# One transformer layer on eight cores: order of the row loads, place of a weights wait, and who casts Wq

## The chip, the cores and the metric

The kernel runs on all 8 cores of one Trainium2 chip. Each core computes one of the 8 batch elements of x, with the same program and the same weights; the cores exchange nothing. The metric is device time in microseconds, that of the slowest core. Cores 0 to 3 are on one die, cores 4 to 7 on the other.

## The reference

For each batch element x (2048 rows, 1024 columns, float32) the reference computes attention with one head and a causal mask, and then a feed-forward with int8 weights:

```
n  = layernorm(x)
K, Q, V = n @ Wk, n @ Wq, n @ Wv
x1 = x + softmax(causal(Q @ K.T / 32)) @ V
m  = layernorm(x1)
s  = max(max|m| of the row, 1e-6) / 127
y  = x1 + (round(m / s) @ weight_q.T) * s * weight_scale + bias
```

## The kernel before

**Work and stages.** The rows are 16 tiles of 128 (NT = 16), the 1024 columns 8 chunks of 128 (KC = 8). TensorE takes bf16 operands, and a *group* is 8 matmuls of 128x512 that add up in one PSUM bank. K is never formed: the scores are n (Wq Wk^T) n^T, so the kernel first makes Wm from the two weights (16 groups "m", two column halves of 8), then queries QT from Wm and the transposed rows xnT (groups "q", by blocks of 4 row tiles), and scores of QT against xnT.

1. *Weights.* SP loads 8 chunks `wl` (a chunk of Wq and half of the chunk of Wk, 768 KB each) and 4 pieces `wr` (the rest of Wk), then tile 0 and tiles 1 to 3 of x. For each chunk ScalarE casts Wq's 1024 columns to bf16 (line 825, semaphore s_wq) and VectorE casts 512 columns of Wk (line 617, s_wk). TensorE takes the first 8 groups chunk by chunk (lines 428 to 432), each round waiting for both casts, and then six groups of the second half (lines 434 to 439).
2. *First rows.* Tiles 0 to 3 are normalised on VectorE (statistics at lines 595 and 598, rstd on ScalarE at lines 817 and 820, the scaling at line 607) and transposed on TensorE (line 404), with the last two m groups, 14 and 15, between the transposes (lines 440 to 445). ScalarE copies the transposes of tiles 0 to 2 into xnT (line 834), VectorE that of tile 3 (line 639). Then come 8 query groups (line 453).
3. *V and the other rows.* GpSimd loads Wv, with a cast to bf16, once s_wk stands at 12 (line 352). Tiles 4 to 15 are normalised in the same way, but transposed by DMA (line 296), into xnT from one of three buffers `xnbuf`. Six buffers `xbuf` hold rows of x. TensorE takes two V groups per tile (lines 454 to 466), with 8 query groups after tile 13. ScalarE copies each V group out of PSUM, and its order is written out by hand: after the two copies of tile t comes rstd of tile t + 6 (lines 855 to 858). VectorE's order is statistics of t + 1, then scaling of t (lines 645 to 648).
4. *Attention and feed-forward.* The feed-forward's weights `wqt` go into the memory of Wv, so GpSimd loads them, with a cast from int8, when all V groups are done (lines 356 to 358). TensorE waits for them ahead of a loop over 16 tiles (line 556). A turn i of the loop has the scores of tile i (lines 494 and 500), the attention of tile i - 2 (line 510), four late query groups in turns 0 to 3 (line 476), and the feed-forward of tile i - 4 (line 530). Softmax, residual, second normalisation and quantising are spread over VectorE, ScalarE and GpSimd. The softmax's result and the quantised rows are transposed by DMA on SP (lines 331 and 316).

**What sets the order around the change.** Each engine runs its program in order and waits on semaphores. SP's order is a queue: for t from 4 to 15 it holds the load of tile t + 2, a wait for the scaled tile t, and the transpose of tile t (lines 292 to 298). A load of tile t of 6 or more waits until tile t - 6 is scaled, because it takes that tile's buffer:

```
for t in range(NT0, NT):
    if t + 2 < NT:
        load_rows(t + 2)
    sy.wait_ge(sem["s_xn"], t + 1)
    sy.dma_start_transpose(
```

Ahead of this loop SP waits for the sixth chunk of Wv and loads tiles 4 and 5 (lines 289 to 291). The scaling of tile t of 7 or more waits for the transpose of tile t - 3 to have landed (line 606). The transposes of TensorE wait for the scaled tile, and from tile 2 on for ScalarE's copy of the tile two before (lines 397 to 402).

## Time and profile before

| what | value |
|---|---|
| time, median of 3 runs | 356.29 us (356.07 to 356.37) |
| the profiled execution's own time | 356.99 us |
| its span, from the first to the last instruction of the slowest core (core 5) | 355.2 us |
| TensorE busy | 326.5 us, 92% |
| VectorE busy | 192.2 us, 54% |
| ScalarE busy | 126.1 us, 36% |
| GpSimd busy | 78.2 us, 22% |
| chain that ended last | TensorE 70%, DMA 15%, VectorE 6% |
| moved by DMA | 50.47 MB, 142 GB/s on average |

The profile takes one execution, and its own time is 1.8 us more than its span, for what lies around the first and the last instruction. Times in a trace are microseconds from the span's start, in a view of a core from that core's own. PE is TensorE's matmuls, DVE VectorE, ACT ScalarE, POOL GpSimd, SPq the issuing of DMAs by SP. The end of a matmul is modelled, so a row of several matmuls lasts about 0.16 us longer than the distance to the next matmul's start. The granted clock is a share of TensorE's full 2.4 GHz.

### The profile page before, as it was taken

What the parts mean: (1) busy time and instruction counts of PE and PEld (TensorE: products, weight loads), DVE (VectorE), ACT (ScalarE), POOL (GpSimd) and SP (SyncE); (2) the same over time, 40 slices, a digit from 0 to 9 for tenths busy, and PEclk for the clock granted to TensorE, in tenths of its full rate; (3) what the DMA queues carried; (4) which work ended last, traced back from release to release, by engine and by line L of the source; (5) the groups of instructions that cost most, each with busy time, mean ns of one, the idle gap of its engine ahead of it and who ended that gap; (6) DMA issues with size and microseconds to landing.
All of it is one profiled execution on the core that took longest, in us unless ns stands there. A gap on an engine that the chain in (4) does not pass through costs nothing.

```text
span 355.2 us, 5287 instructions; the slowest of 8 cores (350.1 to 355.2 us)
## 1 busy us (share of the span) xinstructions
PE 326.5 (92%) x1630; PEld 154.0 (43%) x1630; DVE 192.2 (54%) x364; ACT 126.1 (36%) x233; POOL 78.2 (22%) x46
## 2 busy tenths in 40 slices
PE   8779989999878992699999999999999999999895
PEld 7224544444333440244444444444444444444343
DVE  0117734555553320041236457787787868878875
ACT  2342710333335011022126433543444454344561
POOL 0000400000000001000022025255443435543564
PEclk9899999999999997699999999999999999999999
DMA  7999993478796205206043144486955455876316
GB/s 189 318 337 316 152 159 135 85 157 189 179 196 99 107 0 168 69 17 167 0 70 83 61 84 140 107 167 164 177 154 151 134 135 155 175 183 105 105 60 236
DMA packets 56955, 50.47 MB, mean 142 GB/s; under 512 B 46560, under 2 KB 46816, under 8 KB 56928
## 3 DMA queue, kind: packets, MB, share of 16 engines
q1 hardware_dynamic: 54736, 45.95, 51.1%
q0 software_dynamic: 2192, 4.19, 6.0%
q8 instruction: 13, 0.21, 0.2%
q14 instruction: 14, 0.11, 0.1%
HBM read 31.52 MB, written 8.39 MB: 112 GB/s over the span
## 4 chain that ended last, share of the span: by engine, by line
PE 70%; DMA 15%; DVE 6%; issue 3%; SPq 3%; ACT 1%; DVEq 0%; ACTq 0%; POOLq 0%
PE psF L494 17%; PE psF L510 17%; PE psF L411 13%; PE psBF L530 13%; PE psBF L476 8%; DMA xbuf<-x 7%; DMA xnT<-wl 6%; DVE st L595 3%; DMA wqt_sb<-wqt 2%; SPq L296 2%; PE psF L530 2%; DVE xnbuf L607 1%; SPq L280 1%; PE psF L543 0%; ACT Vt L830 0%
## 5 line engine op out<-in xcount | busy, mean ns | idle before, releaser
L494 PE MATMUL psF<-xnT,QT 128*128 128x512 bf16 (+3 forms) x320 | 63.3, 354 | 9.7 <-DMA wqt_sb<-wqt 9.7
L510 PE MATMUL psF<-Vt,AT_sb 128*128 128x512 bf16 x272 | 61.3, 379 | 1.5 <-DVE x L691 1.5
L364 POOL TENSOR_TENSOR x1b<-x,bb_sb 128x1024 f32<-128x1024 f32 x15 | 35.3, 2351 | 121.3 <-DVE x L691 121.3
L411 PE MATMUL psF<-wv_sb,xnT 128*128 128x512 bf16 x256 | 56.2, 379 | 4.0 <-ACT Vt L830 3.9
L494 PEld LDWEIGHTS psF<-xnT,QT 128*128 128x128 bf16 x320 | 30.5, 99 | 41.9 <-issue 12.7
L530 PE MATMUL psBF<-wqt_sb,xqT 128*128 128x512 bf16 x208 | 47.3, 379 | 0.6 <-DVE xqT L795 0.6
L656 DVE TENSOR_REDUCE st<-psF 128x1 f32<-128x1024 f32 (+7 forms) x24 | 21.5, 911 | 37.4 <-PE psF L494 31.1
L411 PEld LDWEIGHTS psF<-wv_sb,xnT 128*128 128x128 bf16 x256 | 24.8, 98 | 35.2 <-issue 6.3
L510 PEld LDWEIGHTS psF<-Vt,AT_sb 128*128 128x128 bf16 x272 | 25.9, 98 | 31.2 <-issue 1.9
L887 ACT ACTIVATE A_sb<-psF,st 128x1024 bf16<-128x1024 f32 (+7 forms) x24 | 20.6, 859 | 41.2 <-DVE st L660 35.4
L691 DVE SCALAR_TENSOR_TENSOR x<-psF,st,xr 128x512 f32<-128x512 f32 x32 | 23.4, 747 | 17.0 <-PE psF L510 17.0
L411 PE MATMUL psF<-wkT_sb,wqT_sb 128*128 128x512 bf16 x112 | 27.3, 392 | 5.4 <-ACT wqT_sb L825 5.3
L371 POOL TENSOR_TENSOR outf<-t,x1b 128x1024 f32<-128x1024 f32 x12 | 28.2, 2353 | 16.0 <-DVE t L721 16.0
L530 PEld LDWEIGHTS psBF<-wqt_sb,xqT 128*128 128x128 bf16 x208 | 20.2, 98 | 25.2 <-issue 1.1
L411 PE MATMUL psF<-xnT,Wm 128*128 128x512 bf16 x128 | 27.9, 379 | 2.1 <-DVE xnT L639 1.3
L476 PE MATMUL psBF<-xnT,Wm 128*128 128x512 bf16 x128 | 28.3, 379 | 0.0
L595 DVE BATCH_NORM_STATS2 st<-xbuf 128x6 f32<-128x512 f32 x26 | 16.6, 682 | 19.6 <-DMA xbuf<-x 19.6
L727 DVE TENSOR_REDUCE st<-xn 128x1 f32<-128x1024 f32 x15 | 18.3, 1220 | 13.0 <-ACT xn L908 13.0
L830 ACT CAST Vt<-psF 128x512 bf16<-128x512 f32 x32 | 17.0, 586 | 20.3 <-PE psF L411 20.3
L613 DVE CAST QT<-psF 128x512 bf16<-128x512 f32 x16 | 11.1, 692 | 23.1 <-PE psF L411 23.1
L863 ACT ACTIVATE xqf<-xn,st 128x1024 f32<-128x1024 f32 x13 | 14.9, 1148 | 24.0 <-DVE st L736 24.0
L357 POOL DMA_DIRECT2D wqt_sb<-wqt x1 | 0.9, 897 | 95.8 <-PE psF L411 95.8
(83 smaller groups left out, 283.5 us busy)
## 6 DMA issues: line engine op xcount, KB each, us to landing
xr<-x SPq DMA_DIRECT2D x16, 512.0 KB, 4.6
y<-outf SPq DMA_DIRECT2D x14, 512.0 KB, 3.4
xbuf<-x SPq DMA_DIRECT2D x13, 512.0 KB, 5.3
Vt<-wl SPq DMA_DIRECT2D x5, 768.0 KB, 10.8
xnT<-wl SPq DMA_DIRECT2D x3, 768.0 KB, 17.6
wv_sb<-wv POOLq DMA_DIRECT2D x8, 256.0 KB, 10.5
wqt_sb<-wqt POOLq DMA_DIRECT2D x1, 2048.0 KB, 8.8
xnT<-wr SPq DMA_DIRECT2D x3, 512.0 KB, 21.9
```

Of the source, the lines that this page charges most:

```text
L364: g.tensor_add(x1b_of(h)[:], x1[h % 2][:], bb[:]).then_inc(sem["s_x1b"], 1)
L371: g.tensor_add(outf[j % 2][:], t2_of(j), x1b_of(j)[:]).then_inc(sem["s_out"], 1)
L411: ins = te.matmul(psG(g), lhsT, rhs, start=(kc == 0), stop=(kc == KC - 1))
L476: ins = te.matmul(psFF[:, (f % 2) * 512:(f % 2 + 1) * 512], lhsT, rhs, start=(kc == 0), stop=(kc == KC - 1))
L494: ins = te.matmul(psS[k][:, b:b + n], QT[:, kc * S + ti * 128: kc * S + (ti + 1) * 128], xnT[:, c0:c0 + n], start=(kc == 0), stop=(kc == K ...
L510: ins = te.matmul(psMM[:, sl * 512:(sl + 1) * 512], AT_sb[h % 2][:, jj, :], Vt[:, jj * D + sl * 512: jj * D + (sl + 1) * 512], start=(jj = ...
L530: ins = te.matmul(psFFN(j, HALVES[sl]), xqT_of(j)[:, kc, :], wqt[:, kc * D + sl * 512: kc * D + (sl + 1) * 512], start=(kc == 0), stop=(kc ...
L595: v.bn_stats(stt[:, 6 * k:6 * k + 6], xbuf[t % NX][:, k * 512:(k + 1) * 512]).then_inc(sem["s_bn"], 1)
L656: v.reduce_max(stt[:, k:k + 1], psS[k][:, 0:(hi - lo) * 128], axis=AX.X).then_inc(sem["s_max"], 1)
L691: v.scalar_tensor_tensor(x1[h % 2][:, cols], psMM[:, cols], hst[:, 6:7], xr[h % 2][:, cols], ALU.mult, ALU.add).then_inc(sem["s_x1"], 1)
L727: v.reduce_max(st3[h % 6][:, 26:27], xn1_of(h), axis=AX.X, apply_absolute_value=True).then_inc(sem["s_amax"], 1)
L887: s.activation(A_sb[i % 2][:, lo * 128:hi * 128], psS[k][:, 0:(hi - lo) * 128], AF.Exp, scale=1.0 / 32.0, bias=stt[:, 2:3], accum_out=stt[ ...
```

## The change

There are five edits.

- SP loads tiles 4 to 9 ahead of its transposes, and tile t + 6 behind the transpose of tile t, where it loaded tile t + 2 ahead of it.
- TensorE's wait for the feed-forward's weights goes from ahead of the loop into the loop's turn 4, ahead of the first feed-forward tile.
- Of each chunk of Wq, ScalarE casts columns 0 to 511, and VectorE columns 512 to 1023, behind its cast of Wk and with the same semaphore s_wk; TensorE waits for the first at the start of a round and for VectorE's second cast ahead of group 4. The counts of s_wk that later waits take grow by 8.
- TensorE's order of transposes and m groups is T0, T1, g14, T2, T3, g15, where it was T0, g14, T1, g15, T2, T3.
- ScalarE copies the transposes of tiles 1 and 2 ahead of groups 14 and 15, where it copied them behind these.

```diff
@@ sync_program
-            load_rows(NT0)
-            load_rows(NT0 + 1)
+            for t in range(NT0, NT0 + NX):
+                load_rows(t)
             for t in range(NT0, NT):
-                if t + 2 < NT:
-                    load_rows(t + 2)
                 sy.wait_ge(sem["s_xn"], t + 1)
                 sy.dma_start_transpose(
                     xnT[:].rearrange("p (c s) -> p c s", s=S)[:, :, t * 128:(t + 1) * 128],
                     xnbuf[t % 3][:]).then_inc(sem[f"d_xT{t % 3}"], 16)
+                if t + NX < NT:
+                    load_rows(t + NX)
@@ gpsimd_program
-            g.wait_ge(sem["s_wk"], 12)
+            g.wait_ge(sem["s_wk"], 2 * KC + 4)
@@ tensor_program
             for kc in range(KC):
                 te.wait_ge(sem["s_wq"], kc + 1)
-                te.wait_ge(sem["s_wk"], kc + 1)
+                te.wait_ge(sem["s_wk"], 2 * kc + 1)
                 for g in range(KC):
+                    if g == KC // 2:
+
+                        te.wait_ge(sem["s_wk"], 2 * kc + 2)
                     chunks(g, (kc,))
 
             for kcs in ((0, 1), (2, 3), (4, 5, 6, 7)):
-                te.wait_ge(sem["s_wk"], KC + kcs[-1] // 2 + 1)
+                te.wait_ge(sem["s_wk"], 2 * KC + kcs[-1] // 2 + 1)
...
             transposes(0)
+            transposes(1)
             group(NM - 2)
-            transposes(1)
-            group(NM - 1)
             transposes(2)
             transposes(3)
+            group(NM - 1)
...
-            te.wait_ge(sem["d_wqt"], 16)
             for i in range(NT):
...
                 if j == 0:
+                    te.wait_ge(sem["d_wqt"], 16)
                     te.wait_ge(sem["s_evF"], NF - FPT)
@@ vector_program, cast_left
                 v.tensor_copy(wkTs[:, p * D:p * D + 512], wlf[p][:, D:]).then_inc(
+                    sem["s_wk"], 1)
+                v.tensor_copy(wqTs[:, p * D + 512:(p + 1) * D], wlf[p][:, 512:D]).then_inc(
                     sem["s_wk"], 1)
@@ scalar_program
-                s.copy(wqTs[:, p * D:(p + 1) * D], wlf[p][:, 0:D]).then_inc(sem["s_wq"], 1)
+                s.copy(wqTs[:, p * D:p * D + 512], wlf[p][:, 0:512]).then_inc(sem["s_wq"], 1)
...
             rstd(3)
+            copy_out(1)
             copy_groups((14,))
-            copy_out(1)
+            copy_out(2)
             copy_groups((15,))
-            copy_out(2)
```

## Rows read from the trace of the kernel before

**Rows 1.** The page, chain that ended last on core 5: shares of the span by line.

```profile
PE psF L494 17%; PE psF L510 17%; PE psF L411 13%; PE psBF L530 13%; PE psBF L476 8%; DMA xbuf<-x 7%; DMA xnT<-wl 6%; DVE st L595 3%; DMA wqt_sb<-wqt 2%; SPq L296 2%; PE psF L530 2%; DVE xnbuf L607 1%; SPq L280 1%; PE psF L543 0%; ACT Vt L830 0%
```

**Rows 2.** Spans of the cores with their mean granted clock.

```profile
core 3: 353.9 us, clock 0.980
...
core 5: 355.2 us, clock 0.981
```

**Rows 3.** Windows of core 5: length, busy time by engine, granted clock, DMA share, GB/s.

```profile
135.00:145.00 10.00, 0.32 (x2) 0.13 (x2) 0.00 (x0) 0.59 (x1) 0.90 (x1) 0.67 0.71 210
144.80:154.00 9.20, 9.14 (x35) 3.82 (x36) 1.25 (x2) 0.00 (x0) 0.00 (x0) 0.79 0.00 0
154.00:210.00 56.00, 56.00 (x280) 26.59 (x279) 22.46 (x44) 20.46 (x38) 4.70 (x2) 1.00 0.29 68
```

**Rows 4.** Waits of core 5: total us, times, longest.

```profile
PE psF L411 <- ACT Vt L830: 4.8, 4, 1.7
```

**Rows 5.** The chain that ended last, core 5, in order of time: start, us, what.

```profile
65.05 1.30 SPq L296
...
66.46 6.31 DMA xbuf<-x
72.86 1.30 DVE st L595 x2
```

**Rows 6.** Timeline of TensorE on core 5: start, us, work, idle before it.

```profile
60.24 31.24 PE L411 MATMUL psF<-wv_sb,xnT 128*128 128x512 bf16 x144
...
128.12 7.07 PE L411 MATMUL psF<-wv_sb,xnT 128*128 128x512 bf16 x32
144.86 8.95 PE L494 MATMUL psF<-xnT,QT 128*128 128x512 bf16 x32 [9.68 <-DMA wqt_sb<-wqt]
153.65 0.22 PE L500 MATMUL psF<-x0i 128*128 128x128 bf16 x1
```

**Rows 7.** Timeline of TensorE on core 3.

```profile
28.79 2.33 PE L411 MATMUL psF<-wkT_sb,wqT_sb 128*128 128x512 bf16 x6 [2.49 <-ACT wqT_sb L825]
...
49.59 13.97 PE L411 MATMUL psF<-xnT,Wm 128*128 128x512 bf16 x64 [1.26 <-DVE xnT L639]
63.40 41.60 PE L411 MATMUL psF<-wv_sb,xnT 128*128 128x512 bf16 x192
...
126.53 7.07 PE L411 MATMUL psF<-wv_sb,xnT 128*128 128x512 bf16 x32
144.31 9.21 PE L494 MATMUL psF<-xnT,QT 128*128 128x512 bf16 x32 [10.72 <-DMA wqt_sb<-wqt]
153.36 0.22 PE L500 MATMUL psF<-x0i 128*128 128x128 bf16 x1
```

**Rows 8.** Timeline of ScalarE on core 3.

```profile
27.49 1.05 ACT L825 CAST wqT_sb<-xnT 128x1024 bf16<-128x1024 f32 x1 [3.33 <-DMA xnT<-wl]
...
30.78 0.58 ACT L830 CAST Wm<-psF 128x512 bf16<-128x512 f32 x1 [0.27 <-PE psF L411]
...
46.56 1.01 ACT L834 COPY xnT<-psBF 128x1024 bf16<-128x1024 bf16 x1
```

**Rows 9.** Timeline of VectorE on core 3.

```profile
27.50 0.43 DVE L617 CAST wkT_sb<-xnT 128x512 bf16<-128x512 f32 x1 [3.95 <-DMA xnT<-wl]
28.75 0.69 DVE L622 CAST wkT_sb<-xnT 128x1024 bf16<-128x1024 f32 x1 [0.82 <-DMA xnT<-wr]
...
43.21 0.79 DVE L607 TENSOR_SCALAR xnbuf<-xbuf,st 128x1024 bf16<-128x1024 f32 x1
```

**Rows 10.** Timeline of SP on core 5: the last row load ahead of the first transpose.

```profile
51.26 0.40 SPq L275 DMA_DIRECT2D x0i<-x  x1
```

**Rows 11.** The tile xnbuf on core 3: landing of its 12 transposes.

```profile
DMA to landing us min/median/max: 3.0/3.2/5.8
```

**Rows 12.** The chain of core 3: the first feed-forward tile.

```profile
209.09 3.45 PE psBF L530 x16
```

**Rows 13.** A window of core 5 in the stretch of the V groups.

```profile
80.00:89.00 9.00, 9.00 (x44) 4.06 (x42) 4.55 (x8) 2.92 (x8) 0.00 (x0) 1.00 0.83 191
```

## The prediction

> **What bounds the kernel now.** The chain that ended last comes first [rows 1]: nearly all of it is TensorE (lines 494, 510, 411, 530, 476), but three DMA pieces stand in it, the rows of x (7%), the weights on arrival (6%) and the feed-forward's weights (2%). TensorE sets the end, so a microsecond counts when TensorE is idle or at the lower clock, and all that matters is before the first score tile. Next, the cores [rows 2]: the time is that of the slowest of eight, here core 5, and core 3 is 1.3 us behind it. They must be followed apart, because they lose their time in different places.
>
> In core 5's windows [rows 3] TensorE is all but empty from 135 to 145 us (0.32 us busy), and its granted clock is 0.67 there and still 0.79 after it, between its levels of 1.2 and 2.4 GHz; before and behind, it is 1.00. The waits [rows 4] give 4.8 us more in four waits for ScalarE's copies of V. The chain in that stretch [rows 5] says why: a transpose is issued (1.30 us), only then the load of a row tile, which takes 6.31 us to land, and then the statistics. ScalarE has its rstd behind the copies in its order, and so the copies wait for statistics, thus for the load.
>
> The price of a matmul: on core 3 64 of them fill 49.59 to 63.40 [rows 7], 0.2158 us each. The stretch of the V groups, with eight query groups in it, holds 40 groups of 8, so 320 x 0.2158 = 69.05 us. Core 5 takes 60.24 to 128.12 + 32 x 0.2158 = 135.03, that is 74.79: 5.74 too much [rows 6]. Core 3 takes 63.40 to 133.44, 70.04: 0.99 too much [rows 7]. Core 3's fault is instead that its last weight chunk lands late: its last round over the chunks starts at 28.79 and its V groups at 63.40, three microseconds behind core 5's 60.24 [rows 6, 7].
>
> **The change, part by part.**
>
> *Casts.* Each chunk of Wq is cast by ScalarE in 1.05 us, and TensorE starts 0.25 us behind it (27.49 + 1.05 = 28.54; 28.79) [rows 7, 8]. Afterwards ScalarE casts half. No row shows 512 columns from SBUF: the bounds are half of 1.05, 0.52, and ScalarE's copy of 512 columns out of PSUM, 0.58 [rows 8]; I take 0.58, a row with that width, so a gain of 0.47 (at most 0.53; none if something else holds the chunk). The Trainium skill, "ScalarE: Activation LUTs", section "What ACT_TABLE_LOAD costs", has a fixed 186 ns and 0.833 ns for a column: an estimate by it is 0.61 us, and the gain would be 0.43. VectorE gets eight more casts of about 0.43 us. It has just waited 3.95 us for the last chunk, and the next weights keep it idle 0.82 us after its cast, which holds the second cast of 0.43 [rows 9]. TensorE needs VectorE's half only at its fifth matmul, 0.58 + 0.25 + 4 x 0.2158 = 1.69 us after landing; it is there at 0.43 + 0.43 + 0.25 = 1.11. Without that cover the gain falls by the difference. GpSimd's count of 20 is the same point as 12 was, the last cast.
>
> *Order of transposes and groups.* Now T0, g14, T1, g15, T2, T3 and then idle 1.26 us for VectorE's copy of T3 [rows 7]. Afterwards g15 (8 x 0.2158 = 1.73 us) lies over that copy, but T1 comes at once and must wait for tile 1's rows, ready at 43.21 + 0.79 = 44.00 [rows 9], or 0.45 earlier with the casts. From there: T1 43.60, g14 to 45.78, T2 to 46.29, T3 as soon as ScalarE's copy of T1, which now comes ahead of g14's copy. That copy starts at 46.56 now [rows 8]; 0.47 earlier for the casts and about 0.35 for the reordering, it ends near 46.8. T3 to 47.3, g15 to 49.02. So the query groups start at 49.02, where they start at 49.59: **0.57 us for casts and order together**, on both cores. The bounds are 0, if normalisation gives nothing back, and 0.53 + 1.26 = 1.79.
>
> *Rows six ahead.* Three more loads are issued at the start, and load t+6 goes behind transpose t, where load t+3 did. SP's instructions are the same ones, 12 transposes and 12 loads; three loads are moved past SP's wait for tile 4. Nothing then waits: a load has six tiles' time, over 15 us, for its 6.31. The loads of the start are issued from about 51 us on [rows 10], and what three more of them add has until the first transpose at 65.05 [rows 5] to finish. The waits go, 0.99 us on core 3 and 5.74 on core 5; the bounds are 0 and these. What is late next in this stretch is nothing but TensorE: transposes have landed in 3.2 us, 5.8 at most [rows 11], and a tile of V lasts 16 x 0.2158 = 3.45 us, three xnbuf buffers 10.4.
>
> *The weights' wait.* It moves from ahead of the first scores to the first feed-forward tile, at 209.09 on core 3 [rows 12], 65 us behind the end of the load. Only matmuls are behind it in TensorE's order, and the load, 10 us long, stays where it is, behind the last V group on GpSimd. The first scores then wait for copies of V and queries: for the first half they are made, for the second the last copy (0.58) lies beside 16 matmuls (3.45). Gain on core 3: 144.31 - 133.44 = 10.87; on core 5: 144.86 - 135.03 = 9.83. If the cover fails, 0.6 less. The softmax's transposes, issued after scores and exponentials, come after the load has landed, as scores (6.91) and exponentials outlast most of it; and all other queues stand still in that gap.
>
> *The clock.* The first score tile has 32 matmuls, 6.91 us at 0.2158, and lasts 153.36 - 144.31 = 9.05 on core 3 and 153.65 - 144.86 = 8.79 on core 5. Without the gap the clock has no reason to fall: 2.14 and 1.88 us (bounds: 0 and these).
>
> **Sum.** Core 3: 0.57 + 0.99 + 10.87 + 2.14 = 14.57, so 353.9 - 14.6 = 339.3. Core 5: 0.57 + 5.74 + 9.83 + 1.88 = 18.02, so 355.2 - 18.0 = 337.2. The slowest core is then core 3, and the span falls by 355.2 - 339.3 = 15.9 us. The profiled execution's own time is 356.99, so 341.1 for it; the median of the runs is 0.70 lower, 356.29, which gives **340.4 us**.
>
> **Rivals.**
>
> 1. *The casts give nothing*: VectorE's half or the rows of x arrive too late, and that part doesn't do what it says. For it: T1 has a new wait. Against it: VectorE's idle time [rows 9]. The 0.57 is lost: 341.0.
>
> 2. *The row loop still waits.* The copies of V stay bound by statistics, because VectorE and ScalarE take turns in it, or because the DMA engines are busy. Then core 5 keeps its 5.74 and is the slowest with 355.2 - 12.3 = 342.9, a fall of 12.3: 344.0. For it: core 5 needs the whole stretch to get dense. Against it: the wait in the chain is a load's [rows 5], and that one goes.
>
> 3. *Transposes queue behind rows*, the slower end. Rows and transposes share SP's queue. If the transposes stand behind five loads, at the 191 GB/s of a busy stretch of core 5 [rows 13] a load of 0.52 MB takes 2.74 us, so a landing would take 3.2 + 13.7 = 16.9 us. Three tiles then take the landing and 2.3 us (normalise 0.8, issue 1.3, hand-over 0.2), because xnbuf has three buffers. On core 5 tile 4's transpose is issued at about 64.5; tile 13 lands at 64.5 + 1.3 + 4 x 16.9 + 3 x 2.3 = 140.3, and 14 groups (24.2) follow: 164.5. The gain of the other parts is spent when the stretch ends at 135.03 + 9.83 + 1.88 = 146.7, at a landing of about 12.5 us; 164.5 is 17.8 later: 374 us. Against it: between the last load of the start and the first transpose lie 13 us [rows 5, 10], and afterwards one load is issued for each transpose, as now, with landings of 3.2 us. The Trainium skill, "DMA: Bandwidth & Descriptors", section "Queues, rings and completion order", speaks for this rival: descriptors start in ring order, and a completion count lands only after that engine's earlier writes. By that rule a transpose pays for whatever row is still ahead; the trace, with one load ahead, agrees no further than its landings of 3.2 to 5.8 us, and no run here shows five.
>
> **How the numbers follow.** My forecast has a chance of 0.70, the casts for nothing 0.10, the row loop still waiting 0.14, the slower end 0.03; 0.03 is left for a loss between these, 0.01 of it within 0.2% (0.7 us, about what a measurement of this kernel can tell; the three runs lie within 0.3). The range: at the low end, a run in which no core has core 3's late weights, 356.29 - 18.0 = 338.3, and 0.7 for a better order of the start: 337.6. At the high end rival 2, 344.0, and 0.2 for copies: 344.2. It leaves out some 0.15. Faster 0.96, same 0.01, slower 0.03.
>
> **What would show it.** Right: no idle time on TensorE ahead of line 494's first matmul, that tile in about 6.9 us and the granted clock at 1.00 there; query groups start half a microsecond earlier; no wait of line 411 for ScalarE's copies of V; eight cores set apart only by their weights' landing; ScalarE's casts at 0.5 to 0.6. Wrong: a wait at the first feed-forward tile, waits for transposes or for statistics at line 411, landings of transposes over 10 us, an idle time at T1 that is longer than the one saved behind T3.

## The result, and the profile after

The changed kernel takes **339.46 us** (median of 4 runs, 339.01 to 340.89) where the kernel before takes 356.28 in the same comparison: a ratio of 0.9535 (95% interval 0.9507 to 0.9564). The forecast was 340.4 in a range of 337.6 to 344.2. The profiled execution took 339.01 us, and its slowest core, now core 2, has a span of 337.0.

The page of the changed kernel (core 2): TensorE's busy time, share and count; its granted clock in 40 slices; and the chain that ended last, by engine and by line. Scores are now L497, attention L513, the feed-forward L533, the late queries L479.

```profile
PE 320.1 (95%) x1599; PEld 153.0 (45%) x1630; DVE 194.6 (58%) x372; ACT 124.2 (37%) x233; POOL 78.3 (23%) x46
...
PEclk9999999999999999999999999999999999999999
...
PE 82%; DMA 9%; DVE 3%; SPq 3%; issue 2%; DVEq 0%
PE psF L411 25%; PE psF L497 17%; PE psF L513 15%; PE psBF L533 13%; PE psBF L479 8%; DMA x0i<-x 7%; PE psF L533 2%; DMA AT_sb<-A_sb 2%; DVE st L598 2%; SPq L280 1%; SPq L283 1%; PE psF L546 1%; DVE xnbuf L610 1%; DVE st L661 0%; SPq L316 0%
```

The three DMA pieces in the chain of before [rows 1], the loads of x into xbuf, the weights on arrival and the feed-forward's weights, are gone, and line 411 has grown from 13% to 25%: through the V groups the chain now runs along TensorE itself. What there is of DMA now is the load of x's first tile (x0i, 7%), which ends the start, and, near the end, a transpose of the softmax's result.

Spans of the cores after, of those in [rows 2] and of the slowest one:

```profile
core 2: 337.0 us, clock 0.998
core 3: 336.1 us, clock 0.999
...
core 5: 335.5 us, clock 1.000
```

Timeline of TensorE on core 2 after (start, us, work, idle before it): the last round over the chunks, the second and the fourth tile's transposes, the query groups, the V groups, and the first score tile.

```profile
26.76 1.46 PE L411 MATMUL psF<-wkT_sb,wqT_sb 128*128 128x512 bf16 x6 [1.96 <-DVE wqT_sb L622]
...
40.23 0.61 PE L404 MATMUL psBF<-x0i,xnbuf 128*128 128x128 bf16 x8 [0.78 <-DVE xnbuf L610]
...
43.56 0.61 PE L404 MATMUL psBF<-x0i,xnbuf 128*128 128x128 bf16 x8 [0.52 <-DVE xnbuf L610]
...
45.73 13.98 PE L411 MATMUL psF<-xnT,Wm 128*128 128x512 bf16 x63
59.55 48.51 PE L411 MATMUL psF<-wv_sb,xnT 128*128 128x512 bf16 x220
107.89 13.98 PE L411 MATMUL psF<-xnT,Wm 128*128 128x512 bf16 x62
121.70 7.07 PE L411 MATMUL psF<-wv_sb,xnT 128*128 128x512 bf16 x32
128.61 7.07 PE L497 MATMUL psF<-xnT,QT 128*128 128x512 bf16 x31
135.52 0.22 PE L503 MATMUL psF<-x0i 128*128 128x128 bf16 x1
```

Read it beside [rows 6, 7]. From the first V group to the end of the last one is 121.70 + 32 x 0.2158 - 59.55 = 69.06 us, and the sum of its matmuls is 69.05. The first scores start right behind (128.61, with no idle time), and their tile takes 135.52 - 128.61 = 6.91 us. The windows of core 2 over that place, with the granted clock before the DMA share, answer to [rows 3]:

```profile
120.00:130.00 10.00, 10.00 (x48) 4.58 (x47) 1.38 (x2) 2.34 (x4) 0.66 (x1) 1.00 0.00 0
130.00:140.00 10.00, 9.95 (x48) 4.57 (x48) 4.05 (x5) 2.30 (x4) 0.23 (x1) 1.00 0.70 211
```

The load of the feed-forward's weights runs as before (211 GB/s), now under a TensorE that is busy and keeps its clock of 1.00. In the waits of TensorE on core 2 (us in total, times, longest), line 411 no longer waits for ScalarE's copies of V [rows 4], and there is no wait for the weights at the first feed-forward tile:

```profile
PE psF L411 <- DVE wqT_sb L622: 6.8, 8, 2.0
PE psF L513 <- DMA AT_sb<-A_sb: 1.8, 1, 1.8
...
PE psBF L404 <- DVE xnbuf L610: 1.3, 2, 0.8
```

Where the time came from, as means over the eight cores, each stage taken from each core's timeline in the way of [rows 6, 7]:

| stage | before, us | after, us | gain |
|---|---|---|---|
| the last chunk of `wl` lands | 25.64 | 25.34 | 0.30 |
| from there to the first query group | 21.07 | 19.94 | 1.13 |
| V stretch, over its 69.05 us of matmuls | 2.95 (0.99 to 5.74) | 0.02 | 2.93 |
| idle ahead of the first scores | 9.70 (9.33 to 10.87) | 0.00 | 9.70 |
| first score tile | 9.14 (8.20 to 9.54) | 6.91 | 2.23 |
| all behind it | 200.93 | 200.93 | 0.00 |

The sum is 16.29, and the mean span fell from 352.23 to 335.98, by 16.25 (the query groups ahead of the V stretch, 13.8 us before and after, are left out). The slowest core's fell by 18.2.

Of the 1.13 ahead of the query groups a part belongs to the clock. On core 3 of the kernel before, TensorE's last round over the chunks, behind 2.49 us of idle time, takes 2.33 us for six matmuls [rows 7], which take 1.46 in the row of 26.76 above; the granted clock of that window is 0.65:

```profile
28.00:32.00 4.00, 3.21 (x9) 1.27 (x10) 2.77 (x4) 2.65 (x5) 0.00 (x0) 0.65 1.01 336
```

Core 1 has the same behind 2.46 us of idle time. From the landing of the last chunk to the first transpose these two take 15.07 and 14.85 us, the other six 13.4 to 13.8. In the changed kernel no core's clock falls there, though core 6 stands still for longer:

```profile
27.95 1.46 PE L411 MATMUL psF<-wkT_sb,wqT_sb 128*128 128x512 bf16 x6 [2.83 <-DVE wqT_sb L622]
```

The edits don't rule it out: it came on one core each in the traces of runs 5 and 12.

### The profile page after: what moved, and what is told of

Read it like the earlier page. It is cut to its first block, busy times and chain, and to the rows that moved or that the text cites. A ratio compares the mean times of both kernels' runs of the same rounds, so it can differ in the third digit from the quotient of the medians.

```text
span 337.0 us, 5272 instructions; the slowest of 8 cores (334.5 to 337.0 us)
## 1 busy us (share of the span) xinstructions
PE 320.1 (95%) x1599; PEld 153.0 (45%) x1630; DVE 194.6 (58%) x372; ACT 124.2 (37%) x233; POOL 78.3 (23%) x46
## 4 chain that ended last, share of the span: by engine, by line
PE 82%; DMA 9%; DVE 3%; SPq 3%; issue 2%; DVEq 0%
PE psF L411 25%; PE psF L497 17%; PE psF L513 15%; PE psBF L533 13%; PE psBF L479 8%; DMA x0i<-x 7%; PE psF L533 2%; DMA AT_sb<-A_sb 2%; DVE st L598 2%; SPq L280 1%; SPq L283 1%; PE psF L546 1%; DVE xnbuf L610 1%; DVE st L661 0%; SPq L316 0%
## 5 line engine op out<-in xcount | busy, mean ns | idle before, releaser
L513 PE MATMUL psF<-Vt,AT_sb 128*128 128x512 bf16 x263 | 60.5, 379 | 2.2 <-DMA AT_sb<-A_sb 1.8
L497 PE MATMUL psF<-xnT,QT 128*128 128x512 bf16 (+3 forms) x314 | 60.8, 346 | 0.3
L411 PE MATMUL psF<-wv_sb,xnT 128*128 128x512 bf16 x252 | 55.4, 379 | 0.2
L533 PE MATMUL psBF<-wqt_sb,xqT 128*128 128x512 bf16 x205 | 47.0, 379 | 0.5 <-DVE xqT L800 0.3
L497 PEld LDWEIGHTS psF<-xnT,QT 128*128 128x128 bf16 x320 | 30.2, 98 | 30.5
L513 PEld LDWEIGHTS psF<-Vt,AT_sb 128*128 128x128 bf16 x272 | 25.9, 98 | 31.5 <-issue 2.2
L661 DVE TENSOR_REDUCE st<-psF 128x1 f32<-128x1024 f32 (+7 forms) x24 | 21.5, 911 | 25.6 <-PE psF L497 19.7
L835 ACT CAST Vt<-psF 128x512 bf16<-128x512 f32 x32 | 18.5, 584 | 40.5 <-PE psF L411 40.5
L411 PE MATMUL psF<-wkT_sb,wqT_sb 128*128 128x512 bf16 x108 | 25.4, 378 | 7.0 <-DVE wqT_sb L622 6.8
L533 PEld LDWEIGHTS psBF<-wqt_sb,xqT 128*128 128x128 bf16 x208 | 20.2, 98 | 24.8 <-issue 0.7
L479 PE MATMUL psBF<-xnT,Wm 128*128 128x512 bf16 x127 | 28.2, 379 | 0.1
L732 DVE TENSOR_REDUCE st<-xn 128x1 f32<-128x1024 f32 x15 | 18.3, 1220 | 12.5 <-ACT xn L913 12.3
L704 DVE BATCH_NORM_STATS2 st<-x 128x6 f32<-128x512 f32 x32 | 20.4, 680 | 0.0
```

Of the source, the lines that this page charges most:

```text
L411: ins = te.matmul(psG(g), lhsT, rhs, start=(kc == 0), stop=(kc == KC - 1))
L479: ins = te.matmul(psFF[:, (f % 2) * 512:(f % 2 + 1) * 512], lhsT, rhs, start=(kc == 0), stop=(kc == KC - 1))
L497: ins = te.matmul(psS[k][:, b:b + n], QT[:, kc * S + ti * 128: kc * S + (ti + 1) * 128], xnT[:, c0:c0 + n], start=(kc == 0), stop=(kc == K ...
L513: ins = te.matmul(psMM[:, sl * 512:(sl + 1) * 512], AT_sb[h % 2][:, jj, :], Vt[:, jj * D + sl * 512: jj * D + (sl + 1) * 512], start=(jj = ...
L533: ins = te.matmul(psFFN(j, HALVES[sl]), xqT_of(j)[:, kc, :], wqt[:, kc * D + sl * 512: kc * D + (sl + 1) * 512], start=(kc == 0), stop=(kc ...
L661: v.reduce_max(stt[:, k:k + 1], psS[k][:, 0:(hi - lo) * 128], axis=AX.X).then_inc(sem["s_max"], 1)
```

## The experiments

Twelve kernels ran, in three jobs on three chips. On the chip of the first job (runs 1, 4, 7, 8) the kernel before took 359.19 us, in the second (2, 3, 5, 6) 355.94, in the third (9 to 12) 355.45; so within a job times are compared, and between jobs the ratios to the kernel before or the stages of the traces. The changed kernel itself ran again in the third job alone; in the first, run 8 (339.51 us), which differs from it in the order of the transposes and groups alone, stands in for it. None of the twelve leaves out a part of the computation. Unless said otherwise each is the changed kernel with one edit.

**1. The wait put back ahead of the loop.**

```diff
+            te.wait_ge(sem["d_wqt"], 16)
             for i in range(NT):
...
                 if j == 0:
-                    te.wait_ge(sem["d_wqt"], 16)
```

> The changed kernel, with the wait for the feed-forward's weights back ahead of the loop; all else as changed. Theory (the gain is the idle time and the lower clock behind it): TensorE idle 9.5 to 10.9 us again ahead of the first score tile, that tile at 8.8 to 9.5 us in place of 6.91, so 339.5 + 10 + 2.2 = 351.7 us. Rival (the wait only changed its place, or the denser kernel lost clock elsewhere): less than 6 us slower, at most 345.

Measured: 352.18 us (351.37 to 353.93), ratio 0.9827 (0.9780 to 0.9873). TensorE's timeline on core 2, and a window of it (busy PE first, the granted clock before the DMA share):

```profile
139.66 8.82 PE L497 MATMUL psF<-xnT,QT 128*128 128x512 bf16 x31 [10.85 <-DMA wqt_sb<-wqt]
148.31 0.22 PE L503 MATMUL psF<-x0i 128*128 128x128 bf16 x1
```

```profile
130.00:140.00 10.00, 0.34 (x1) 0.14 (x2) 0.00 (x0) 0.00 (x0) 0.27 (x1) 0.65 0.71 210
```

The idle time is back on every core (9.3 to 11.0 us), and so is the long first tile (8.56 to 9.52; here 148.31 - 139.66 = 8.65). That is 12.7 us over run 8 on the same chip, with the row loop dense; by the stages of the traces it is 10.2 for the idle time and 1.95 for the tile, in the mean of the cores. The wait and the clock behind it are the bulk of the gain.

**2. Only the wait moved**, in the kernel before: the same two lines, the other way round.

> The kernel before with one edit: the wait for the feed-forward's weights moved to its first tile. Theory: idle time ahead of the first score tile under 0.3 us, that tile at 6.91 us, and the waits in the V groups stay: 356.3 - 12.3 = 344.0 (343 to 345). Rival (the parts need each other): more than 346.

Measured: 342.92 us (341.70 to 343.37), ratio 0.9623 (0.9580 to 0.9666), 13.0 below the kernel before on that chip and just under the expected 343 to 345. TensorE on core 3, its slowest:

```profile
132.26 7.07 PE L494 MATMUL psF<-xnT,QT 128*128 128x512 bf16 x32
139.17 0.22 PE L500 MATMUL psF<-x0i 128*128 128x128 bf16 x1
```

No idle time, and 6.91 us for the tile, though core 3 spends 3.59 us of idle time in its V stretch. So the wait's gain doesn't need the dense row loop. The two experiments bracket it: 12.7 taken away from the end, 13.0 added at the start.

**3. TensorE kept busy in the wait.** As 1, but ahead of the wait TensorE waits for the last copy of V and then multiplies zeros 165 times, for about 9.4 us, into a bank that nobody reads.

```diff
+            wait_copied(te, NQ3 + KC - 1)
+            idle_turns(165)
+            te.wait_ge(sem["d_wqt"], 16)
             for i in range(NT):
```

> The changed kernel with the wait back ahead of the loop, and 165 matmuls of 128 columns on zeros ahead of the wait, which write a PSUM bank that nobody reads then. Theory: the granted clock falls because TensorE is idle; with the matmuls the first score tile takes 6.9 us at granted clock 1.00, and 2.2 us of what the wait costs are not paid: 349.5, where the kernel with the wait alone stands at 351.7. Rival (the clock falls for another reason, or the first tile is slow because of the load's traffic): the tile stays at 8.8 us or more, 351.7.

Measured: 350.13 us (348.51 to 350.68), ratio 0.9824 (0.9778 to 0.9870). TensorE on core 0, then on core 4:

```profile
126.70 9.38 PE L423 MATMUL psF<-zeros 128*128 128x128 bf16 x165
137.30 7.07 PE L497 MATMUL psF<-xnT,QT 128*128 128x512 bf16 x32 [1.23 <-DMA wqt_sb<-wqt]
144.21 0.22 PE L503 MATMUL psF<-x0i 128*128 128x128 bf16 x1
```

```profile
140.27 7.97 PE L497 MATMUL psF<-xnT,QT 128*128 128x512 bf16 x30 [2.83 <-DMA wqt_sb<-wqt]
```

The zeros and what was left of the wait take 10.4 to 12.2 us, 1.1 more in the mean than the wait of run 1. But on five cores, core 0 among them, the score tile behind it takes 6.90 or 6.91 us, without a change of its own. On cores 2, 4 and 6, where 2.84, 2.83 and 1.97 us stayed idle, it took 8.0 to 8.6. So the slow first tile comes from TensorE's standing still and not from the load, which runs beside the zeros here and beside the idle time there (and beside the scores of the changed kernel, which take 6.91). How long it may stand still these rows don't settle: core 1 was idle for 2.67 us and its tile took 6.90. The time lies between the two theories' values and doesn't tell them apart, because the slowest core is one of the three and the wait itself was longer; the tiles do.

**4. The old order of the rows.**

```diff
-            for t in range(NT0, NT0 + NX):
-                load_rows(t)
+            load_rows(NT0)
+            load_rows(NT0 + 1)
             for t in range(NT0, NT):
+                if t + 2 < NT:
+                    load_rows(t + 2)
...
-                if t + NX < NT:
-                    load_rows(t + NX)
```

> The changed kernel with the row loads in their old order (tile t+2 ahead of the transpose of tile t). Theory: in the 40 groups after the first query groups the waits for ScalarE's copies come back, 1 to 6 us by core, 2.9 on average as in the trace of before; slowest core +3, so 342.5 us (341 to 344.5). Rival (the other parts move the loop enough that rows are no longer late): no wait of line 411 over 0.5 us, 339.5.

Measured: 345.48 us (343.92 to 346.68), ratio 0.9631 (0.9586 to 0.9675): 6 us over run 8 on the same chip, more than any theory gave. The waits of TensorE on core 6, the slowest, and the chain there (start, us, what):

```profile
PE psF L411 <- ACT Vt L835: 5.6, 5, 2.0
```

```profile
64.29 1.32 SPq L296
...
65.71 6.94 DMA xbuf<-x
...
72.75 1.30 DVE st L598 x2
...
75.20 1.23 SPq L296
```

It is the pattern of [rows 5]: issue, load, statistics, next issue, and TensorE waits for it in the end. The mechanism is right, and the price was too low. By core the V stretch is 4.67, 4.72, 3.24, 4.43, 2.27, 1.87, 7.22 and 5.79 us too long, 4.3 in the mean; before it was 2.95 in the mean. What a load takes in this loop (6.94 here, 5.47 at the next turn of the chain) differs from turn to turn and from core to core, and the slowest of eight cores gets the worst of it.

**5. Four rows ahead in place of six.**

```diff
-            for t in range(NT0, NT0 + NX):
+            for t in range(NT0, NT0 + 4):
...
-                if t + NX < NT:
-                    load_rows(t + NX)
+                if t + 4 < NT:
+                    load_rows(t + 4)
```

> The changed kernel with the rows four tiles ahead of the transposes in the queue, not six (before, a load stood right behind the transpose of three tiles earlier). Theory: with d tiles ahead, d - 1 tiles pass per scaling, issue of the transpose, landing of the load and statistics, 0.8 + 1.3 + 6.3 + 1.7 = 10.1 us: 5.0 us per tile at three (TensorE needs 3.45), 3.4 at four. So four is just enough: waits at line 411 under 1 us on each core and 339.5 to 340.3. Rival (it is the number of loads issued early that counts, three of them): half of the gain, 341.

Measured: 338.43 us (338.21 to 339.36), ratio 0.9500 (0.9455 to 0.9546), about 1 us under the expected range; no changed kernel ran on that chip. The V stretch is 0.02 us over its matmuls on every core, with no wait in it. The last row is the landing of the DMA transposes on core 2 (minimum, median, maximum):

```profile
DMA to landing us min/median/max: 3.1/4.0/7.0
```

Four ahead is enough: what matters is that the load no longer stands in the circle of issue, load, statistics and next issue that run 4 shows. The edit's "six" is the number of buffers, not a need.

**6. Two more loads ahead of each transpose.** Ahead of every transpose SP loads 512 KB of x twice more, into free memory that nothing reads. This is the slower rival, made real.

```diff
             for t in range(NT0, NT):
                 sy.wait_ge(sem["s_xn"], t + 1)
+                for n in range(2 * (t - NT0), 2 * (t - NT0) + 2):
+                    if n >= 8:
+                        sy.wait_ge(sem[f"d_e{n % 8}"], 16 * (n // 8))
+                    sy.dma_start(EX[n % 8][:], x_h[t * 128:(t + 1) * 128, :]).then_inc(
+                        sem[f"d_e{n % 8}"], 16)
                 sy.dma_start_transpose(
```

> The changed kernel with two more row loads of 512 KB ahead of each of the 12 DMA transposes in SP's queue, into memory that is free in that stretch; what they load is not used. This measures the slower rival, transposes behind rows. Theory of the rival: a transpose lands behind the loads ahead of it, 2 x 1.6 to 2.7 us later, at 8 to 10 us in place of 5; three tiles need the landing and 2.3 us, against 10.35 us of TensorE, so above a landing of 8 us TensorE waits for transposes, and each us above costs 4 us in all: 339.5 to 350. Against it (the queue does not hold transposes back): landings stay at 5 us, 339.5.

Measured: 362.48 us (360.97 to 363.58), ratio 1.0175 (1.0123 to 1.0227), slower than the kernel before and 12 us over the top of the expected range. On core 2 (lines lie 8 further on): TensorE's waits; SP's issues of two of the transposes; the landing of all twelve; and one window of the stretch.

```profile
PE psF L419 <- DMA xnT<-xnbuf: 18.3, 8, 5.0
```

```profile
68.25 6.13 SPq L300 DMA_TRANSPOSE xnT<-xnbuf  x1
...
76.14 5.01 SPq L300 DMA_TRANSPOSE xnT<-xnbuf  x1
```

```profile
DMA to landing us min/median/max: 6.6/9.5/11.4
```

```profile
96.00:112.00 16.00, 8.53 (x32) 3.45 (x34) 4.77 (x9) 3.23 (x8) 0.00 (x0) 0.88 1.10 269
```

The transposes land in 7.9 to 9.5 us in the median of a core, where the changed kernel has this on core 2 (4.6 to 5.5 on the eight):

```profile
DMA to landing us min/median/max: 3.2/5.3/7.2
```

The V stretch is 18.5 to 26.0 us too long, and what TensorE waits for in it are transposes, but for 0.7 to 0.9 us on four cores. The granted clock, 0.88 in that window, is down where TensorE stands idle. More than the whole gain was lost at these landings, where the prediction's formula has it lost at 12.5 us: with two loads more the issue of a transpose on SP takes 1.96 to 6.37 us on this core (up to 7.22 on core 3), not the 1.30 of [rows 5], and it stands ahead of the landing in the same chain. The Trainium skill, "DMA: Bandwidth & Descriptors", section "Queues, rings and completion order", has descriptors start in ring order; the landings, 3.2 to 3.4 us in the median before, 4.6 to 5.5 with the rows behind, 7.9 to 9.5 with two loads ahead, agree with it. They would agree as well with transposes and loads sharing busy DMA engines (their share is 1.10 in the window above); the runs don't part the two.

**7. ScalarE casts whole chunks again.** VectorE's second cast, TensorE's wait for it and the counts go back.

```diff
-                te.wait_ge(sem["s_wk"], 2 * kc + 1)
+                te.wait_ge(sem["s_wk"], kc + 1)
                 for g in range(KC):
-                    if g == KC // 2:
-                        te.wait_ge(sem["s_wk"], 2 * kc + 2)
...
-                v.tensor_copy(wqTs[:, p * D + 512:(p + 1) * D], wlf[p][:, 512:D]).then_inc(
-                    sem["s_wk"], 1)
...
-                s.copy(wqTs[:, p * D:p * D + 512], wlf[p][:, 0:512]).then_inc(sem["s_wq"], 1)
+                s.copy(wqTs[:, p * D:(p + 1) * D], wlf[p][:, 0:D]).then_inc(sem["s_wq"], 1)
```

> The changed kernel with ScalarE casting all 1024 columns of Wq's chunks. Theory: from the start of the cast (the landing) to the first matmul of the last round 1.30 us in place of 0.87, and all behind it 0.4 us later: 339.9. Rival (VectorE's half is what TensorE waits for, or the rows of x set the start): the query groups start where they do now, relative to the landing of the last chunk within 0.15 us, and the time stays at 339.5.

Measured: 341.64 us (339.39 to 343.16, 6 runs), ratio 0.9518 (0.9475 to 0.9561); 2.1 over the next run, 8, on the same chip, and more than expected. A chunk's first matmul starts 1.29 to 1.47 us behind its landing (0.86 or 0.87 in the changed kernel): 0.43 to 0.6 a chunk, where the forecast has 0.47. But from the last landing to the query groups there are 21.38 us in the mean of the cores, 1.44 more than 19.94. VectorE on core 3 of this kernel shows something no step had:

```profile
37.66 1.28 DVE L595 BATCH_NORM_STATS2 st<-xbuf 128x6 f32<-128x512 f32 x2
39.46 0.21 DVE L598 BATCH_NORM_AGGREGATE st<-st 128x2 f32<-128x12 f32 x1 [0.52 <-DVE st L595]
```

Between the statistics of tile 2 and their aggregation VectorE stands still for 0.5 us, though its own earlier instruction is all that it could wait for. The kernel before has the same (its core 5):

```profile
39.92 0.21 DVE L598 BATCH_NORM_AGGREGATE st<-st 128x2 f32<-128x12 f32 x1 [0.53 <-DVE st L595]
```

In the changed kernel the gap is not there, and VectorE's work on the first tiles is what the second and fourth transposes wait for. One such gap appears much later instead, at 89.95 us on core 5, where nothing waits for VectorE:

```profile
89.95 0.21 DVE L601 BATCH_NORM_AGGREGATE st<-st 128x2 f32<-128x12 f32 x1 [0.46 <-DVE st L598]
```

A part of the 2.1 us has another place: at the end of that execution core 0, the slowest, waits 2.8 us for the last transpose of the softmax's result, where the changed kernel's cores wait 0.3 to 1.8. Of the 1.15 us by which the mean span exceeds run 8's, 0.77 lie behind the first score tile, where the edit changes nothing.

**8. The old order of transposes and groups**, on TensorE and in ScalarE's copies.

```diff
             transposes(0)
-            transposes(1)
             group(NM - 2)
+            transposes(1)
+            group(NM - 1)
             transposes(2)
             transposes(3)
-            group(NM - 1)
...
-            copy_out(1)
             copy_groups((14,))
-            copy_out(2)
+            copy_out(1)
             copy_groups((15,))
+            copy_out(2)
```

> The changed kernel with the old order of transposes and the last two m groups on TensorE and ScalarE. Theory: from the first transpose to the first query group 7.0 to 7.4 us as before, in place of 6.6 to 6.9; idle 1.26 behind the fourth transpose in place of 0.66 behind the first; 0.3 to 0.5 us slower, 339.9. Rival (the rows of x set the end of both orders): the same start, 339.5.

Measured: 339.51 us (338.95 to 340.80, 6 runs), ratio 0.9474 (0.9440 to 0.9508). TensorE on core 3:

```profile
47.81 13.97 PE L411 MATMUL psF<-xnT,Wm 128*128 128x512 bf16 x64 [1.26 <-DVE xnT L644]
```

The idle time behind T3 is back. The query groups start 20.61 us behind the last landing in the mean of the cores, 0.67 later than in the changed kernel, but that spread is 19.6 to 21.9 over the cores of this one execution, and the load of x's first tile lands later in it (the table in the section on the prediction): from there on it takes no longer than the changed kernel. In the time the order shows no gain: what it saves behind T3 it loses ahead of T1, where the changed kernel waits 0.66 to 1.47 us, for a tile that VectorE has not scaled yet.

**9. Whole chunks on ScalarE, with eight small instructions at VectorE's start.** As 7, and VectorE first clears eight single columns that are written again before they are read; its program is then as long as in the changed kernel.

```diff
+            for n in range(8):
+                v.memset(st3[n % 6][:, 24 + n // 6:25 + n // 6], 0.0)
```

> ScalarE casts all of Wq's chunks as before the change, and VectorE has 8 memsets of one column more at its very start (0.06 us each), so that its program is as long as the changed one. In the three kernels without VectorE's second cast the traces have a gap of 0.51 to 0.53 us on VectorE ahead of tile 2's aggregation, on each of 8 cores; in those with it there is none. Theory (the gap hangs on where the instruction stands in VectorE's program): no gap here, the first matmul of the last round still 1.30 to 1.47 us behind the landing, and the query groups start 20.4 to 20.6 us behind the last chunk's landing, where they start 19.6 to 20.0 in the changed kernel and 20.7 to 22.1 with the casts undone: 340.3. Rival (the gap comes with ScalarE's long casts): the gap of 0.5 stays, and with it 341.5.

Measured: 338.93 us (338.53 to 340.53, 6 runs), ratio 0.9546 (0.9508 to 0.9585). VectorE on core 4, the place of 7:

```profile
37.25 1.28 DVE L597 BATCH_NORM_STATS2 st<-xbuf 128x6 f32<-128x512 f32 x2
38.63 0.21 DVE L600 BATCH_NORM_AGGREGATE st<-st 128x2 f32<-128x12 f32 x1
```

The gap is gone on every core, although ScalarE casts 1024 columns (1.29 to 1.47 us from landing to matmul), and one stands at about 90 us as in the changed kernel. So it hangs on where an instruction stands in VectorE's program, and not on the casts. From the last landing to the query groups are 20.38 us in the mean, 1.00 less than in 7; of these 0.42 are an earlier landing of x's first tile and 0.57 lie behind it, which is the gap. The 0.44 that are left to the changed kernel are not ScalarE's longer cast: they too lie ahead of the landing of x's first tile, and behind it this kernel takes no longer (the table below). The time, expected at 340.3, is that of the changed kernel on the same chip (run 10).

**10. The changed kernel once more**, in the job of 9, 11 and 12.

> The changed kernel itself, on the chip of the next three, so that they can be compared with it. 339.5 us by every theory, and again no idle time of VectorE over 0.2 us between the statistics of tile 2 and their aggregation.

Measured: 339.11 us (337.58 to 340.38, 6 runs), ratio 0.9536 (0.9495 to 0.9576). The query groups start 19.91 us behind the last landing, as in the first profile (19.94).

**11. ScalarE's half in two pieces.**

```diff
-                te.wait_ge(sem["s_wq"], kc + 1)
+                te.wait_ge(sem["s_wq"], 2 * kc + 1)
                 for g in range(KC):
+                    if g == KC // 4:
+                        te.wait_ge(sem["s_wq"], 2 * kc + 2)
...
-                s.copy(wqTs[:, p * D:p * D + 512], wlf[p][:, 0:512]).then_inc(sem["s_wq"], 1)
+                for q in range(2):
+                    s.copy(wqTs[:, p * D + 256 * q:p * D + 256 * (q + 1)],
+                           wlf[p][:, 256 * q:256 * (q + 1)]).then_inc(sem["s_wq"], 1)
```

> The changed kernel with ScalarE's half of a chunk cast in two pieces of 256 columns; TensorE waits for the first at the start of a round and for the second ahead of group 2. Theory A (ScalarE's cast is what TensorE waits for): the first matmul 0.6 to 0.7 us behind the landing in place of 0.87. Theory B (VectorE's casts are): still 0.87. By both the time stays within 0.2 us of the changed kernel, 339.4, since four normalised tiles, one after the other on VectorE from the landing of x on, set the end of the start.

Measured: 338.25 us (337.82 to 339.69, 6 runs), ratio 0.9525 (0.9488 to 0.9563). ScalarE and TensorE on core 5:

```profile
25.67 0.71 ACT L832 CAST wqT_sb<-xnT 128x256 bf16<-128x256 f32 x2 [2.28 <-DMA xnT<-wl]
```

```profile
26.32 1.46 PE L411 MATMUL psF<-wkT_sb,wqT_sb 128*128 128x512 bf16 x6 [1.11 <-DVE wkT_sb L621]
```

TensorE starts 26.32 - 25.67 = 0.65 us behind the landing, where it was 0.86 or 0.87. So what it waits for at a chunk of the changed kernel is ScalarE's cast, though the trace puts that wait down to VectorE's second one (L622), which comes last. The time is not clearly different from run 10's: by then VectorE's work on the first four tiles, not TensorE, ends the start (20.04 us from landing to query groups, against 19.91).

**12. The last transpose ahead of the last output.** In the loop's last turn SP issues the 512 KB of output behind the transpose of the softmax's result. This is aimed at what is late next.

```diff
+                if i != NT - 1:
+                    out_rows()
                 if i < NT:
...
+                if i == NT - 1:
+                    out_rows()
```

(out_rows holds the wait and the output that stood there.)

> The changed kernel with one output of 512 KB moved behind the transpose of the last attention tile on SP, in the last turn alone. In the traces TensorE waits 0.3 to 1.8 us for that transpose ahead of the last attention. Theory: the transpose is issued about 1 us earlier, the wait falls to what VectorE's residual leaves (about 1 us by the row of before that names it, 1.47), and the time falls by up to 0.5 us: 339.0. Rival (the residual holds TensorE anyway, or the output comes late and holds GpSimd at the end): 339.5 or slower.

Measured: 337.72 us (337.40 to 338.55, 6 runs), ratio 0.9505 (0.9466 to 0.9545), the lowest median of all, 1.4 below run 10 on the same chip; the two ranges of runs overlap, and in the profiles the mean spans differ by 0.2 (334.75 and 334.95), so most of the 1.4 isn't shown to be the edit's. SP and TensorE on core 2, first the changed kernel, then this one:

```profile
307.24 2.74 SPq L331 DMA_TRANSPOSE AT_sb<-A_sb  x1
...
312.87 3.61 PE L513 MATMUL psF<-Vt,AT_sb 128*128 128x512 bf16 x15 [1.78 <-DMA AT_sb<-A_sb]
```

```profile
306.03 1.25 SPq L334 DMA_TRANSPOSE AT_sb<-A_sb  x1
...
311.01 3.61 PE L518 MATMUL psF<-Vt,AT_sb 128*128 128x512 bf16 x16 [0.21 <-DMA AT_sb<-A_sb]
```

TensorE's wait for that transpose, on all cores of the changed kernel 0.3 to 1.8 us, is left on one core with 0.2. It has the look of 6 at a small scale: a transpose behind a transfer of 512 KB takes longer to issue (2.74 us against 1.25) and lands later.

## Why the prediction was right, and where its steps were off

**The weights' wait: right.** It was put at 10.87 us on core 3 and 9.83 on core 5; the idle time is 0 on all cores, and no wait appeared at the first feed-forward tile. Putting the wait back costs 12.7 us together with its clock (run 1), moving it alone gains 13.0 (run 2); the two terms together were 13.0 and 11.7.

**The clock: right.** 2.14 and 1.88 us were given for the first score tile, and it went to 6.91 us with the granted clock at 1.00. Run 3 shows the reason, TensorE's standing still, to be the right one. What the step left out is the same thing in the start: "core 3's fault" was put down to its late weights, but of the three microseconds that it was behind core 5 only 1.47 are the landing (27.49 against 26.02), and 1.69 are the lower clock of its last round.

**Rows six ahead: right, with the range of the loss too narrow.** The V stretch came down to its matmuls on all cores, 5.74 us on core 5 and 0.99 on core 3, and rival 2 did not come. Run 4 loses 6 us and not 5.74 at most on a core: 7.22 on its slowest. The numbers of [rows 6, 7] were a draw of one execution. Landings did not stay at 3.2 us, as the step had them, but rose to 4.6 to 5.5 in the median, 7.3 at most; that is still below the 10.4 us that three buffers of xnbuf give.

**Casts and order, 0.57 us: this step failed, and its number came near by luck.** From the last landing to the query groups 1.13 us were gained, inside the bounds of 0 to 1.79. ScalarE's cast of 512 columns took 0.62 us, where 0.58 was taken:

```profile
24.69 0.62 ACT L830 CAST wqT_sb<-xnT 128x512 bf16<-128x512 f32 x1 [1.48 <-DMA xnT<-wl]
33.69 1.29 DVE L598 BATCH_NORM_STATS2 st<-x0i 128x6 f32<-128x512 f32 x2 [1.12 <-DMA x0i<-x]
```

(Core 3 of the changed kernel.) The estimate by the Trainium skill, "ScalarE: Activation LUTs", section "What ACT_TABLE_LOAD costs", was 0.61, and its gain of 0.43 a chunk is the 1.30 to 0.87 that was measured. But the forecast's step carried that gain on to the query groups through VectorE's normalisation, "0.45 earlier with the casts". The second row shows what it left out: VectorE's first statistics wait for the load of x's first tile (0.6 to 1.7 us on all eight cores), and no cast makes that land earlier. Cut at this point, where VectorE starts on x's first tile, the start of each kernel is, in us:

| kernel | last chunk to x's first tile, mean | from there to the query groups, mean | the same, quickest core |
|---|---|---|---|
| before | 7.90 | 13.17 | 12.36 |
| changed | 7.77 | 12.17 | 11.62 |
| 7, casts undone | 8.74 | 12.64 | 12.14 |
| 8, order undone | 8.67 | 11.94 | 11.62 |
| 9, casts undone, eight instructions more | 8.32 | 12.07 | 11.61 |
| 10, changed again | 7.96 | 11.95 | 11.62 |
| 11, finer casts | 8.17 | 11.87 | 11.62 |

With VectorE's gap the quickest core takes 12.14, without it 11.61 or 11.62, whoever casts and in whatever order: the gap costs its own 0.53, and casts and order show no gain of their own. The 1.00 us that the changed kernel gained behind x's first tile are this gap and, in the mean of eight cores, about 0.5 from cores 1 and 3 with their lower clock; without these two cores the mean before is 12.69, 0.52 more than after. That the edit moves the gap out of the first tiles is a chance of where instructions fall, not its mechanism. Rival 1, the casts for nothing, was therefore nearer than its 0.10 in what ends the time, and one of its two reasons, that the rows of x arrive too late, is the one that the traces show.

**The sum and the slowest core.** The forecast had core 3 slowest with 339.3 and core 5 at 337.2; they came out at 336.1 and 335.5, and the slowest core has 337.0. For core 5 the terms hold: 5.72 + 9.83 + 1.88 + 0.73 (casts and order) + 1.16 (its last chunk landed earlier, 24.86 and not 26.02) are 19.3 of its 19.7. For core 3, 2.8 of the 3.2 us between are its late weights: the last chunk landed at 27.49 before and at 24.69 after. (Its start behind the landing gained 1.48 in place of 0.57, with the clock in it, and behind the first score tile it lost 0.4.) The step that failed there is "the slowest core is then core 3", which took one execution's landing for a property of the core. In none of the later profiles is core 3's landing that late. That case stood at the low end of the range, 338.3; the median of 339.46 lies between it and the forecast.

**The slower rival is real, but not at this load.** Its price formula was too kind: with a landing of 9.5 us it ends the V stretch at 64.5 + 1.3 + 4 x 9.5 + 3 x 2.3 + 24.2 = 134.9, some 7 us late on core 2 of run 6, where it ended at 153.9, 26 us late. The formula had 1.3 us for each issue, and these grew to as much as 6.37. It also has no lower clock: on core 2 the waits are 18.3 of the 26 us, and behind them rows of matmuls take up to 1.7 us longer than at the full clock (5.30 us for 16 at 79.50, where the same 16 take 3.61 at 86.40). What each of these adds to the 26 us wasn't measured apart. What kept it away is what was argued: one load issued for each transpose, as before.

## What to carry to other kernels

Put a wait where its data is first used, also across a loop that the data seems to belong to: the gap it closes gives its own length, and the lower clock behind it on top. In a queue that carries both what refills a pipeline and what drains it, issue the refill far enough ahead that no load stands in the cycle, and count what stands ahead of the latency-bound transfer at each place. Before a faster step is carried on to the end of its stage, look for what else the stage waits for: the casts were 0.43 us a chunk faster, and the stage ended with the load of x. Where a time is that of the slowest of several cores, price each step by all of them, since one execution's worst core is a draw.

## What was not expected of the hardware

- VectorE stands still for 0.46 to 0.53 us at fixed places of its program, on every core and in every profile (39.92 us on core 5 before, 89.95 after). Counted over all that the trace holds of VectorE, waits on semaphores too, these two are its 60th and its 188th entry. Take all such idle times of over a quarter of a microsecond, with no other engine and no DMA to wait for: on each of the eight cores they lie at entries 60, 445, 572 and 700 in the kernels with the shorter VectorE program (before, runs 2 and 7; 0.29 to 0.53 us), and at 188, 316 and 829 in all the others (0.30 to 0.48 us; on some of their cores at 701 too). These are steps of 128 from the 60th, or one entry behind. So with eight more instructions ahead (run 9) the places stay and other instructions fall on them; at the 60th there is then a wait on statistics, and no idle time shows. The Trainium skill, "Runtime: NRT & Kernel Launch", section "Instruction fetch mechanics", has instructions fetched in blocks of 256 and the crossing mostly hidden. The fixed places would fit a block's end, the distance of 128 does not fit a block of 256, and no run here shows the fetch itself.
- A DMA transpose that SP issues takes 1.2 to 1.3 us to issue behind little [rows 5], 2.74 behind one transfer of 512 KB at the loop's end, and up to 7.22 in run 6.
- Idle time alone doesn't tell whether the clock falls. With 2.67 us idle one core kept the full clock behind it, and with 1.97 another did not (run 3); at the chunks of the weights it fell behind 2.46 and 2.49 us (cores 1 and 3 before) and not behind 2.83 (core 6 after). What else decides stays open.
